# ScalarE copies a unit's first product ahead of the preceding unit's last activation, and the first tile's ranks wait for half of a write

## The edit

`copy_p1(st, u + 1)` moves from the start of the next unit to a place ahead of `act_t1(st, u)`: in the loop behind `ranks_hi`, and in unit 1, which is written out, ahead of `ranks_hi`. Ahead of the first half unit, ScalarE's wait for the second half of the write of X moves behind the first `ranks_projected` and `ranks_hi`. TensorE's half unit waits for both tiles' ranks in two waits, of which the second comes behind the first four pairs of rank products.

```diff
             def unit(st, u):
                 if not isinstance(u, int):
-                    copy_p1(st, u)
                     down_ranks_hi(st, u - 1, at_step(st, u - 1, AD))
                 hi(st, u + 1, A11)
...
                 gate_t1(st, u)
+                if isinstance(u, int):
+                    copy_p1(st, u + 1)
                 ranks_hi(st, u + 1)
+                if not isinstance(u, int):
+                    copy_p1(st, u + 1)
                 act_t1(st, u)
...
             def last_unit(st):
                 u = FT - 1
-                copy_p1(st, u)
                 down_ranks_hi(st, u - 1, at_step(st, u - 1, AD))
...
                 else:
-                    act.wait_ge(x_saved[1], 16)
                     act.wait_ge(t3_raw, 1)
                     ranks_projected(st, 0)
                     act.wait_ge(t4_raw, 1)
                     ranks_hi(st, 0)
+                    act.wait_ge(x_saved[1], 16)
                     hi(st, 1, A11)
                     ranks_projected(st, 1)
...
                 pe.wait_ge(lt_lo, st * FT + 1)
-                pe.wait_ge(tm_lo, (st + 1) * 2)
+                pe.wait_ge(tm_lo, st * 2 + 1)
                 add_ranks(BANK_F, 0, 0, False)
                 add_ranks(BANK_F, 1, 0, True).then_inc(unit_step, 4)
+                pe.wait_ge(tm_lo, st * 2 + 2)
                 add_ranks(BANK_D, 0, 1, False)
                 add_ranks(BANK_D, 1, 1, True).then_inc(unit_step, 8)
```

## The computation

```python
def lora_add(base, inp, A, B):
    t = einsum('bri,bni->bnr', A[0][ids], inp)
    return base + einsum('bor,bnr->bno', B[0][ids], t) * 0.5
gate = lora_add(einsum('bnh,fh->bnf', x, W_gate), x, A_gate, B_gate)   # F = 2752, H = 1024
up   = lora_add(einsum('bnh,fh->bnf', x, W_up), x, A_up, B_up)
act  = silu(gate) * up
x    = x + lora_add(einsum('bnf,hf->bnh', act, W_down), act, A_down, B_down)
```

## The kernel as it stood

| | before |
|---|---|
| median of 3 runs | 2155.53 us (2154.31 to 2156.25) |
| the profiled execution | 2159.61 us |
| its span | 2158.0 us |
| TensorE busy | 2085.9 us, 97% |
| VectorE busy | 1611.2 us, 75% |
| ScalarE busy | 967.1 us, 45% |
| mean granted TensorE clock | 0.994 |
| TensorE waits between 700 and 900 us of the span, the four in the answer | 3.1, 2.0, 0.6 and 0.6 us |

### Profiler output for the unedited kernel

The page is one execution under the profiler, slowest core; times in us unless marked ns, Lnnn a source line. Parts: engine busy times, 40 slices in busy tenths (PEclk is TensorE's granted clock), DMA queues, the critical chain, the costliest instruction groups (busy, mean ns, idle before and its releaser), DMA issues.

```text
span 2158.0 us, 34284 instructions
## 1 busy us (share of the span) xinstructions
PE 2085.9 (97%) x10432; PEld 1770.7 (82%) x10432; DVE 1611.2 (75%) x2134; ACT 967.1 (45%) x1269; POOL 111.9 (5%) x197
## 2 busy tenths in 40 slices
PE   2998999999999999999999999999999999999998
PEld 2998888878887788888888888888888888888887
DVE  7795999989998887878877337458887888753433
ACT  2222888778886433434343225333434333333222
POOL 3100000000001223200000000000000000000000
PEclk9999999999999999999999999999999999999999
DMA  5998999989998567743433986534343434255554
GB/s 167 340 338 331 338 352 352 345 319 344 360 360 301 160 178 195 204 106 97 109 97 107 282 235 214 185 106 128 97 109 97 109 92 109 70 152 189 195 176 135
DMA packets 260518, 441.53 MB, mean 205 GB/s; under 512 B 147638, under 2 KB 151926, under 8 KB 240758
## 3 DMA queue, kind: packets, MB, share of 16 engines
q1 hardware_dynamic: 246934, 410.79, 58.0%
q0 software_dynamic: 11360, 29.92, 4.6%
q10 hardware_dynamic: 2176, 0.26, 0.1%
HBM read 400.74 MB, written 63.73 MB: 215 GB/s over the span
## 4 chain that ended last, share of the span: by engine, by line
PE 85%; DVE 7%; DMA 3%; issue 2%; ACT 1%; DVEq 0%; SPq 0%; ACTq 0%
PE ps L2049 20%; PE ps L2050 19%; PE ps L2051 19%; PE ps L1971 5%; PE ps L1972 5%; PE ps L1973 5%; PE ps L1943 4%; DMA W<-in_w 2%; PE ps L2128 2%; PE ps L2127 2%; PE ps L1980 1%; DMA kept_rows<-X 1%; DVE part L1414 1%; PE ps L2164 1%; PE ps L2163 1%
## 5 line engine op out<-in xcount | busy, mean ns | idle before, releaser
L2049 PE MATMUL ps<-rows,oph 128*128 128x512 f32 x1196 | 468.3, 392 | 4.6 <-ACT tmp L867 4.0
L2050 PE MATMUL ps<-rows,oph 128*128 128x512 f32 x1196 | 467.8, 391 | 0.0
L2051 PE MATMUL ps<-rows,opl 128*128 128x512 f32 x1196 | 466.2, 390 | 0.0
L1414 DVE TENSOR_TENSOR part<-W,part 128x2048 fp32r<-128x2048 f32 x152 | 344.6, 2287 | 23.3 <-ACT part L802 22.9
L802 ACT ACTIVATE part<-W 128x2048 fp32r<-128x2048 f32 x152 | 291.0, 1917 | 105.8 <-DMA W<-in_w 99.0
L1510 DVE TENSOR_TENSOR tmp<-ps,tmp 128x512 f32<-128x512 f32 (+1 forms) x340 | 234.1, 689 | 129.3 <-PE ps L2128 65.1
L1507 DVE TENSOR_TENSOR wdl<-wraw,wdh 128x1024 fp32r<-128x1024 f32 x92 | 112.7, 1225 | 259.6 <-ACT wdh L867 259.6
L2049 PE MATMUL ps<-acb_h,wdh 128*128 128x512 f32 (+1 forms) x736 | 280.6, 381 | 2.5 <-DVE acb_l L1507 2.5
L2050 PE MATMUL ps<-acb_l,wdh 128*128 128x512 f32 (+1 forms) x736 | 279.6, 380 | 0.0
L2051 PE MATMUL ps<-acb_h,wdl 128*128 128x512 f32 (+1 forms) x736 | 279.6, 380 | 0.0
L2049 PEld LDWEIGHTS ps<-rows,oph 128*128 128x128 f32 x1196 | 225.6, 189 | 49.5 <-DVE opl L1507 4.5
(11 more groups left out here) (227 smaller groups left out, 2838.9 us busy)
## 6 DMA issues: line engine op xcount, KB each, us to landing
W<-in_w SPq DMA_DIRECT2D x152, 1024.0 KB, 7.2
raw<-in_wgu SPq DMA_DIRECT2D x168, 256.0 KB, 2.8
wraw<-in_wd SPq DMA_DIRECT2D x84, 512.0 KB
toep<-kpad SPq DMA_DIRECT2D x32, 1024.0 KB, 9.8
lraw<-picked_b SPq DMA_DIRECT2D x88, 256.0 KB, 4.1
raw<-kept_acts SPq DMA_DIRECT2D x88, 256.0 KB, 3.5
kept_acts<-tmp SPq DMA_DIRECT2D x84, 256.0 KB, 2.4
rraw<-kept_rows SPq DMA_DIRECT2D x36, 256.0 KB, 5.4
```

The costliest lines, as they stand in the source:

```text
L1414: V.tensor_tensor(out=wl[c][:], in0=W[:, c], in1=wh[c][:].bitcast(F32), op=ALU.subtract).then_inc(w_lo, 1)
L2049: mm(to, lhsT=wh, rhs=mh, start=start, stop=False)
L2050: mm(to, lhsT=wh, rhs=ml, start=False, stop=False)
L2051: return mm(to, lhsT=wl, rhs=mh, start=False, stop=stop)
```

## On the chip

About level: a run takes 0.33% less time than it did.

| | before | after |
|---|---|---|
| median | 2154.39 us of 18 runs (2151.31 to 2158.58) | 2146.44 us of 18 runs (2142.47 to 2153.39) |
| ratio after / before | | 0.9967, 95% interval 0.9960 to 0.9974 |
| span of the profiled execution | 2158.0 us | 2142.0 us |
| TensorE busy | 2085.9 us | 2077.5 us |

The account below looks back on a forecast made before the run. TensorE, busy for 97% of the span, was taken to set the time, so only its own waits could come back: 2.0 + 3.8 + 0.9 = 6.7 us, giving 2148.9 us, range 2146.8 to 2151.8.

Parts of the forecast that it names:

- 2.0 us from the wait for the second tile's low ranks: Start of stage 0: the first cut falls into ScalarE's idle time, the second comes about 2.1 us earlier; TensorE gains 2.0 us.
- this is kept: Units after the start of stage 0: VectorE's chain also moves about 2 us earlier, so the 2.0 us gain stays.
- 0.5 us of the 3.1 us wait to stay: Unit 2 of stage 0: the copy of P1 can end at about 732.8, so 0.5 us of TensorE's wait stays.
- a new wait of about 1.2 us for the low ranks: Unit 2 of stage 0: the third product ends near 735.7, but VectorE's low ranks are ready only at 736.87.
- net 3.8 us: Unit 2 of stage 0: 3.1 + 2.4 - 0.5 - 1.2, about 3.8 us, if shorter waits leave the clock at 1.00.
- The price of the slow clock: Unit 2 of stage 0: products at clock 0.50 for some 5.5 us lose 2.3 to 2.7 us beside the wait.
- the idle time, 0.9 us: Stage 1: TensorE's same wait for the copy, 0.91 us at full clock, goes, giving 0.9 us.
- the new order costs nothing in the loop: Loop: the copy delays the last activation by a few tenths of a us at most; TensorE needs it some 5 us later.
- The way to the slower side: Loop: copy's wait delays last activation and VectorE; 0.3 us reaching TensorE in some 38 passes gives about 2160 us; slower: chance 0.03.

## Looking back

### Why the prediction was right

The forecast was 2148.9 us, 6.7 us below before, with a range of 2146.8 to 2151.8. Measured were 2146.44 us against 2154.39 us in the same series, a ratio of 0.9967 or 7.1 us (5.6 to 8.6). The median lies 0.4 us below the low end of the range, but the kernel before was itself 1.1 us lower in that series than in the three runs that the forecast started from; the gain, which is what was forecast, was 7.1 where 6.7 was said, and the ratio taken of the 2155.53 us of those three runs is 2148.4 us. (2155.53 less 6.7 is 2148.8, not 2148.9 as forecast.) That 6.7 came so near to 7.1 is in part luck: the terms were read from one execution, and its slow stretch was the longest that any of the profiles shows.

The main cause is that TensorE no longer waits 3.14 us in unit 2 of the first stage for ScalarE's copy of the first product, and no longer runs the product behind that wait at half clock. The copy had stood behind the cut of the second activation, which waited for VectorE, and started 3.13 us behind the sigmoid; now it starts 0.54 us behind it. From the start of the rank products to the end of unit 2 the change took 41.51 to 37.81 us, 3.7 of the 7.15 us that the two traces differ by behind the write of X. With the copy moved alone and the rest as before, the same stretch was 37.92 us. With the 1.20 us of the second stage, where the same wait went, the copy accounts for 4.9 us and the write's wait at the start of the stage for 2.2 us.

- The forecast first took 2.0 us from the wait for the second tile's low ranks, since ScalarE could cut the first ranks without the write's second half. Measured: the first rank product comes 2.18 us earlier behind the write. With only the write's wait moved, the kernel was 2.2 us ahead at the end of unit 2, slow products left out; with only TensorE's wait split, 0.2 us, in a profile in which TensorE's clock had fallen earlier and brought it 0.87 us late. The write's wait is the cause; the split added 0.2 us to it.
- It then said that this is kept, because VectorE's chain moves with it. It was: unit 2's wait for the copy was 3.17 and 3.16 us in the two kernels that had this part and not the copy, and did not grow.
- In unit 2 it expected 0.5 us of the 3.1 us wait to stay, a new wait of about 1.2 us for the low ranks, and the clock at 1.00: net 3.8 us. Measured: 0.54 us, 1.00 us, 1.00, net 3.7; in it is a new wait of 0.2 us for a cut activation, which the forecast did not have. With the copy put behind the rank cut, 0.96 us later, TensorE waited 1.49 us once and the end was the same to 0.01 us, so VectorE's low ranks are what binds now.
- The price of the slow clock, 2.3 to 2.7 us, was read from one execution. It was 2.4 there, but 1.5, 1.4 and 1.6 us in three other kernels with the same wait. An estimate from the mean of these four: in an average execution this part of the gain is nearer 1.7 us than 2.4, unit 2's nearer 3 us, and the whole nearer 6.5, which the timed interval of 5.6 to 8.6 us holds as well as 7.15. The Trainium skill, "TensorE: Matmul & The Clock Gate", section "What's actually happening", says that the number of matmuls at the half clock varies from run to run of the same kernel, and puts it down to where the kernel's start falls. These traces have 12, 8, 7 and 8 products of over 0.5 us behind a wait of 3.1 to 3.2 us in mid-kernel; the number varies here too, but with one execution of each of four kernels they do not show it for one kernel.
- For the first units of stage 1 it took the idle time, 0.9 us. This term was too small: 34.59 us became 33.39, 1.2 us. A wait costs more than the idle time that the profile lists. Products start 0.23 us apart but take 0.39 us each, so the listed idle time begins 0.16 us later than the next product would have; and the first product behind the wait is followed only after 0.34 us (1474.84 to 1475.18), 0.11 us more than the usual 0.23. 0.91 + 0.16 + 0.11 = 1.18 us.
- That the new order costs nothing in the loop was right: with the loop's order put back, the stretch from the write to unit 2 was 66.52 us, as with the change, the loop behind it 0.24 us longer, and the time 2146.80 us.
- The way to the slower side, 0.3 us in each of 38 passes, did not happen. In the loop ScalarE's copy now waits 0.44 us for TensorE ahead of the last activation, but no wait of TensorE followed.

### What to carry to other kernels

On an engine that is busy 97% of the time, list its few remaining waits one by one, and price each at its idle time, plus the restart (here 0.15 us beside a wait of 2.03 us and 0.29 us beside one of 0.91 us), plus what the products behind it lose when the clock falls (here 1.4 to 2.4 us behind a wait of 3.1 us). Before crediting a whole wait, look for the next operand in line: here 1.0 of the 3.14 us came back as a wait for the low ranks. The other way round, a loss of TensorE ahead of such a wait can cost nearly nothing: with the copy alone moved, the clock fell behind the 2.0 us wait for the ranks and the rank products took 1.4 us longer, of which 0.1 us was left at unit 2. And where two profiles differ in their spans, cut both at the first instruction that the change can touch: here 8.85 of the 16.0 us lay ahead of it.

### What the runs showed of the hardware

- The granted clock fell with each of the four waits of 3.1 to 3.2 us in unit 2, and with none of 0.5, 1.0 or 1.5 us there. Behind the wait of 2.0 us for the ranks at the start of the stage it stayed at 1.00 in the profile before and fell to 0.57 over 4 us in that of the kernel with the copy alone moved: a wait of the same length had either outcome.
- The fall was not tied to the start or end of the wait. Over the last 3.20 us of the waits in unit 2 the clock was 0.83 before, 0.94 with the write's wait alone moved and 0.99 with TensorE's wait alone split, and the products were slow from the first on (before 0.50 over the 5.5 us that followed, with all twelve slow). With both of these waits changed and the copy as before it was 1.00, and the fall came about 1 us behind the end, after four products at full pace.
- In two of the eight profiles (before, after and the six variants) the clock was 0.59 over the first 4 us behind the write of X, and 1.00 in the six others, with the same waits of 0.69, 0.68 and 0.36 us ahead. What decided between them stays open; it moved TensorE by 0.87 us.
- At the half clock matmuls of 512 columns started 0.427 us apart, at the full clock 0.228 us: 1.87 times and not twice.
